# A mixture-of-experts layer in split fp32: the low part of the experts' first weights made by VectorE instead of GpSimd

**Profile.** The page is one execution under the profiler, slowest core; times in us unless marked ns, Lnnn a source line. Parts: engine busy times, 40 slices in busy tenths (PEclk is TensorE's granted clock), DMA queues, the critical chain, the costliest instruction groups (busy, mean ns, idle before and its releaser), DMA issues. The chain is left out here.

```text
span 3799.7 us, 57819 instructions
## 1 busy us (share of the span) xinstructions
PE 3257.2 (86%) x17410; PEld 2607.7 (69%) x17410; DVE 2419.0 (64%) x3621; ACT 1987.3 (52%) x3450; POOL 1698.6 (45%) x2191
## 2 busy tenths in 40 slices
PE   8999977899999999999999961989999988999980
PEld 6888855677666766676667640777777777777760
DVE  6777756888888888888888821443443344344334
ACT  2222226777777777777777711434343443444434
POOL 0000000156666666666666673444454554455442
PEclk9999988999999999999999965999999999999995
DMA  7666674466566656665666523555556565555648
GB/s 250 224 221 221 227 233 105 127 162 161 149 156 162 157 152 157 162 155 149 161 162 156 150 70 110 166 165 159 161 159 177 173 178 162 159 163 158 186 119 359
DMA packets 338371, 644.52 MB, mean 170 GB/s; under 512 B 39056, under 2 KB 137936, under 8 KB 333536
## 3 DMA queue, kind: packets, MB, share of 16 engines
q1 hardware_dynamic: 300000, 574.51, 49.5%
q0 software_dynamic: 35840, 50.60, 7.5%
q10 hardware_dynamic: 2304, 16.78, 1.0%
HBM read 422.90 MB, written 219.09 MB: 169 GB/s over the span
## 5 line engine op out<-in xcount | busy, mean ns | idle before, releaser
L746 DVE TENSOR_REDUCE att_neg_max<-att_ps_s 128x1 f32<-128x1024 f32 x512 | 606.5, 1217 | 80.9 <-PE att_ps_s L538 75.8
L651 ACT ACTIVATE att_prob<-att_ps_s,att_neg_max 128x1024 f32<-128x1024 f32 x512 | 570.7, 1116 | 120.7 <-DVE att_neg_max L746 103.7
L1034 POOL TENSOR_TENSOR exp_w_lo<-exp_w_raw,exp_w_hi 128x2816 fp32r<-128x2816 f32 x63 | 409.5, 6500 | 243.3 <-ACT exp_w_hi L1025 243.3
L538 PE MATMUL att_ps_s<-att_k,att_q 64*128 64x512 f32 x3072 | 434.0, 414 | 58.0 <-ACT att_prob L651 27.3
L834 POOL DMA_INDIRECT slots<-att_entry,att_slot x384 | 402.5, 1048 | 154.8 <-issue 98.7
L538 PEld LDWEIGHTS att_ps_s<-att_k,att_q 64*128 64x128 f32 x3072 | 279.8, 188 | 170.8 <-issue 128.0
L498 PE MATMUL att_ps_t<-att_ident,att_diff 128*128 128x128 f32 x2048 | 274.1, 277 | 80.5 <-ACT att_diff_lo L597 80.5
L693 DVE SCALAR_TENSOR_TENSOR att_diff<-att_prob,att_weight 128x1024 f32<-128x1024 f32 x256 | 328.5, 1283 | 7.1
L498 PEld LDWEIGHTS att_ps_t<-att_ident,att_diff 128*128 128x128 f32 x2048 | 225.2, 141 | 123.8 <-issue 116.1
L76 PE MATMUL exp_ps_ab<-exp_x_t,exp_sw_hi 128*128 128x512 f32 x704 | 284.4, 404 | 24.9 <-DVE exp_sw_lo L1326 24.9
L78 PE MATMUL exp_ps_ab<-exp_x_t,exp_sw_lo 128*128 128x512 f32 x704 | 276.4, 393 | 0.0
(11 more groups left out here) (210 smaller groups left out, 8582.3 us busy)
## 6 DMA issues: line engine op xcount, KB each, us to landing
exp_w_raw<-in_w_t SPq DMA_DIRECT2D x64, 1408.0 KB, 6.2
att_k<-k_parts SPq DMA_DIRECT2D x260, 256.0 KB
att_v<-v_parts SPq DMA_DIRECT2D x64, 1024.0 KB, 9.9
att_q<-q_parts SPq DMA_DIRECT2D x260, 128.0 KB
v_parts<-proj_v_out SPq DMA_DIRECT2D x64, 512.0 KB, 3.4
x_parts<-att_x_t SPq DMA_DIRECT2D x64, 512.0 KB
exp_x_t<-x_parts SPq DMA_DIRECT2D x16, 2048.0 KB, 12.7
exp_w_raw<-in_w_t SPq DMA_DIRECT2D x64, 512.0 KB, 4.8
```

Of the source, the lines that this page charges most:

```text
L538: last = nc.tensor.matmul(ps_s[s][:, cols], q_buf[q % 2][rows, q_part, q_cols], k_buf[q % 2][rows, k_part, cols], start=m == 0, stop=m == 2)
L651: nc.scalar.activation(prob[s][i][:], ps_s[s][:], ACT.Exp, bias=neg_max[:, s, i : i + 1], accum_out=total).then_inc(exp_done[s], 1)
L746: nc.vector.tensor_reduce(neg_max[:, s, i : i + 1], ps_s[s][:], AX.X, ALU.max, negate=True).then_inc(max_done[s], 1)
L1034: engine.tensor_tensor(w13[1][:], w13_raw[:], w13[0][:].bitcast(F32), ALU.subtract).then_inc(w13_lo_done, 1)
```

**Starting point.**

| | before |
|---|---|
| runs, us | 3791.91, 3792.45, 3804.15; median 3792.45 |
| profiled execution | 3801.43 us, span of its instructions 3799.7 us, mean granted clock 0.943 |
| busy over the span | PE 86%, PEld 69%, DVE 64%, ACT 52%, POOL 45% |
| the expert stage | from about 2290 to 3700 us of the span |
| its steady part (2451.83 to 3613.09) | PE 1053.3 us busy, DVE 474.2, ACT 475.5, POOL 583.4 |

**Reference program.**

```python
# xf: (8192, 512) tokens; buf[e]: the up to 128 tokens of expert e (top 6 of 64 per token)
xe = xpad[buf]                                                   # gather, (64, 128, 512)
h = silu(einsum('ecd,eid->eci', xe, w1)) * einsum('ecd,eid->eci', xe, w3)   # 352 wide
ye = einsum('eci,edi->ecd', h, w2)
routed = sum over a token's 6 experts of gate * ye[expert, slot]
z = silu(xf @ sw1.T) * (xf @ sw3.T) @ sw2.T                      # shared expert, 704 wide
out = layernorm(x + routed + z)
```

**Modification.** The low part of the next expert's w13 is made by VectorE (`nc.vector`) and no longer by GpSimd. In VectorE's queue it stands in each slot behind the low part of the turned middle values (line 1176) and ahead of the third unit. GpSimd goes from `pool_after` to the wait for the z additions without it. The subtraction of expert 0, ahead of the loop, was VectorE's before and stays so. Buffers, semaphores and all other orders are as they were.

```diff
-        def w13_low(eng, engine, e):
-            eng.wait_ge(w13_hi_done, e + 1)
-            engine.tensor_tensor(w13[1][:], w13_raw[:], w13[0][:].bitcast(F32), ALU.subtract).then_inc(w13_lo_done, 1)
+        def w13_low(dve, e):
+            dve.wait_ge(w13_hi_done, e + 1)
+            nc.vector.tensor_tensor(w13[1][:], w13_raw[:], w13[0][:].bitcast(F32), ALU.subtract).then_inc(w13_lo_done, 1)
@@ dve_group
                 nc.vector.tensor_tensor(e_hid_t[1][0:LAST, HT - 1, :], ps_et[0:LAST, (HT - 1) * P : HT * P], e_hid_t[0][0:LAST, HT - 1, :].bitcast(F32), ALU.subtract).then_inc(eht_copied, 1)
+                if not (final and r == PER - 1):
+                    w13_low(dve, e + 1)
                 dve_unit(dve, g, PLAN[r][2])
@@ pool_group
                 if not (first and r == 0):
                     pool_after(pool, *before)
-                if not (final and r == PER - 1):
-                    w13_low(pool, nc.gpsimd, e + 1)
                 if not (first and r == 0):
                     pool_z_free(pool, *before)
@@ block.vector
-                w13_low(dve, nc.vector, 0)
+                w13_low(dve, 0)
```

**Forecast.** TensorE sets the pace, idling mainly in each group's first expert. Removing the waits and slow clock, less a new wait, saves 141 us: 3801.4 to 3660 profiled, or 3651 from the median 3792.45; range 3634 to 3690.

**Outcome.** The edit saved 3.5% of the run time.

The changed kernel takes 3662.31 us (median, 3660.79 to 3665.80) against 3793.68 for the kernel before in the same set of runs (3791.91 to 3804.15): 0.965 of its time, 95% interval 0.963 to 0.967. The profiled execution took 3661.0 us where that of before took 3801.4. The forecast was 3651, in a range of 3634 to 3690.

What follows compares the result with a forecast made beforehand.

Steps and rivals of the forecast that it cites:

- The sum: Expert stage: (10.35 - 1.17) x 15 = 138 us for groups 1 to 15, plus 3 for group 0, together 141.
- undisturbed group of 72.6: A group of four experts without waits or slow clock: 72.6 us against 82.95 measured, an excess of 10.35.
- new wait: PE before the next group's first unit, behind expert 3's w13_low and z3 copy on VectorE: 1.17 us, 15 times, 17.6.
- the long wait: Expert 0, PE before ps_y, as GpSimd's w13_low holds VectorE's line 1190: 98.7 us gone, the half-speed clock with it.
- the load was to be there before ScalarE is free: Expert 0: the next weights' load lands by 3041.3, ScalarE is free at 3042.03; it had waited 1.80 us.
- The first product's wait, moved ahead by one unit: PE before ps_a: 23.7 us of waiting for GpSimd's w13_low goes, mostly moved to before the group's first unit.
- the pair: First product's wait removed (23.7 us) less the wait added before the first unit (17.6): 6.1 us gained over the stage.
- The clock did not fall at the new wait: Rival: PE's granted clock falls after the 1.17 us wait, costing 26 to 39 us: 3677 to 3690; chance 0.13.
- PE waits for no gather: Rival: VectorE's w13_low holds GpSimd, a late gather delays PE's transposes, up to 46 us: 3651 to 3697; chance 0.06.
- slower-than-before rival: VectorE's w13_low is itself held by what GpSimd keeps; gain lost at 8.6 us length, 3822 at 9.6; chance 0.04.
- d - 1.9: Slower-than-before case: what expert 3 costs a group in us, before 2.6 of clock, if VectorE's w13_low lasts d.
- Experts 0 to 2: VectorE's added 3.09 us subtractions there cost PE nothing: expert 0 covered, expert 1 covered by 1.3, expert 2 nothing.

Runs made afterwards that it cites:

- expert 3 alone: Kernel before with w13_low on VectorE only in expert 3 of each group, GpSimd keeping those of experts 0 to 2: 3718.18 us against 3786.82, 0.981.
- second profile: The kernel before, unchanged, profiled once more: 3792.64 us; its first profiled execution took 3801.4.

**Why the prediction was right, and where it was off.**

*The sum.* 141 us were forecast for the profiled execution, 140.4 came: 3801.4 to 3661.0 against a forecast 3660. Groups of 73.8 were forecast, 73.73 measured. The undisturbed group of 72.6, put together from the experts without a wait and PE's own pieces, held: 73.73 less the new wait of 1.05 is 72.7. Two smaller readings were off, and the sum does not rest on them. The page's clock digits do not say "a tenth under full" (they are the same at 1.00). And the 6.0 us a group for the long wait averages in group 0, which waits 1.86; over the other 15 it is 6.3, which leaves 2.3 for the clock and not 2.6.

*The long wait and its clock.* Right in cause and in size: PE's wait is gone, no line 1192 is held, and the clock is at 1.00. The extra reading instruction on GpSimd brings the hold back, the writing one does not, so this cause is shown. What the prediction did not see is that expert 3's subtraction had a part in the length of the hold: it made GpSimd late for the one in expert 0. That it also made ScalarE's load late the prediction had said, and the expectation for expert 3 alone forgot it. Since both go, neither changes the sum; with expert 3 alone they gave 69 us where my terms give 8. One step on the way did not come out: the load was to be there before ScalarE is free, and in the changed kernel ScalarE still waits for it in expert 0 of 11 of the 14 groups, up to 2.0 us (a load took up to 9.9 to land, 7.5 was the most before). PE does not feel it.

*The first product's wait, moved ahead by one unit.* Right: 1.17 forecast, 1.05 measured, on the z copy. The 0.12 is mostly the overlap of neighbouring instructions on VectorE (0.08 and 0.09 in the rows above), less the 0.06 from the copy's end to PE's start; the forecast had neither. It is 2 us in all. With w13_low taken from GpSimd in expert 0 alone, the old wait stays and the time is 10 us above the changed kernel's; 6 were forecast for the pair.

*The step that failed* is the last one: from the profiled execution to the median. The 141 us were counted in an execution in which all of groups 1 to 15 were held, and I took them off a median that was 9 us lower as if that were an offset of the measurement. The second profile has one group that escaped the hold and lasts 9 us less, so a part of the gain is already in some runs of the kernel before. The gain between the medians is 131, the forecast 3651 is 11 us low, and most of that is these 9. That the runs of the median had such a group is argued from the second profile; they have no profile of their own. The row to look at was the one that I used to name the cause: VectorE and GpSimd started within 0.4 us of each other, and such a race need not end the same way every time.

*The rivals.* The clock did not fall at the new wait of 0.81 us; at 3.81 it does. In between it does not go by the length alone: with expert 3 alone on VectorE, waits of 1.86 to 2.2 us were followed by 0.50 in some groups and by 1.00 in others. PE waits for no gather but the stage's first (8.6 us, 8.9 before). The slower-than-before rival had its mechanism right: where w13_low on VectorE was made to wait for a GpSimd instruction, it took 9.29 us in expert 3, PE's wait was 7.02 plus 0.16 (d - 1.9 gives 7.4), and the kernel was 1.3% slower than before. It had put the point from which that decides at 8.6. Nothing that GpSimd keeps does this: no w13_low of the changed kernel is above 3.09.

*Experts 0 to 2.* Counted at nothing, and nothing is what the changed kernel shows. The forecast cover of 1.3 us for the load in expert 2 held: ScalarE waits for none there. With the subtraction one unit later on VectorE the cover is gone, and so is a second one that the prediction did not look at: the low part of the gathered rows then stands behind w13_low.

**What to carry to other kernels.**

Before moving work between VectorE and GpSimd, look for VectorE instructions of one line that take several times their median, and see what on GpSimd ends at a fixed distance before they do: the price of a GpSimd instruction can be paid in another engine's queue, two steps from it. Where a moved step stands in its new queue is worth a look at what follows it: in expert 3 the copy that frees PSUM had better go first (8 to 10 us), and the same order in all four experts was 31 us slower than that, since something else stood behind there. And where it hangs on less than a microsecond or so which of two engines comes first, one profile is one outcome of a race; look at two before a gain counted in one is set against a median.

**What the runs showed of the hardware that was not expected.**

A start that is recorded earlier does not keep an instruction from being held: line 1190 began 0.40 us before GpSimd's subtraction by the record and was held by it to its end (0.45 in one group of the second profile); it escaped where it began 1.25 us before and was through, and once with 1.16. GpSimd's record may itself begin early: behind the issue of a DMA the subtraction is recorded from before that issue's end (2883.22 against 2883.76 above) and for 6.7 to 6.9 us, where it takes 6.26 elsewhere. A held instruction ends its own length less 0.13 us after GpSimd's, for 0.69 as for 3.08 us. The Trainium skill, page "SBUF — State Buffer", section "Who interferes with whom", says that issue order decides who blocks; the rows with 0.40 us show that the recorded start is not the moment of issue.
